# Attention and expert block on one core: another order for the head, and the last batch's normaliser made on VectorE

**Trace summary.** How to read it: one execution, slowest core, us unless ns; L and a number is a source line. 1 busy time by engine, 2 the same in 40 slices (tenths; PEclk the granted TensorE clock), 3 DMA queues, 4 the chain that set the end, 5 groups by cost and what they waited for, 6 DMA issues and landing times.

```text
span 375.4 us, 6525 instructions
## 1 busy us (share of the span) xinstructions
PE 341.1 (91%) x2066; PEld 200.7 (53%) x2066; DVE 264.8 (71%) x468; ACT 192.2 (51%) x377; POOL 192.7 (51%) x160
## 2 busy tenths in 40 slices
PE   6577696999999999999999999989999998799996
PEld 6464463333434434454534444433345488599995
DVE  0446756578779889948979966978983674374854
ACT  2314363464774765745755755556767552155331
POOL 9100939736598498595598687744455500000000
PEclk9858998999999999999999999999999999699999
DMA  8996527970317326323452451640722407000000
GB/s 210 231 276 234 170 65 157 229 152 1 100 48 23 84 66 22 67 85 14 14 146 10 15 146 4 22 137 11 25 86 9 16 2 24 3 2 2 25 2 24
DMA packets 16778, 27.75 MB, mean 74 GB/s; under 512 B 5478, under 2 KB 12198, under 8 KB 16624
## 3 DMA queue, kind: packets, MB, share of 16 engines
q1 hardware_dynamic: 16752, 27.43, 40.6%
HBM read 17.99 MB, written 0.46 MB: 49 GB/s over the span
## 4 chain that ended last, share of the span: by engine, by line
PE 67%; DVE 16%; DMA 7%; issue 4%; ACT 2%; SPq 1%; DVEq 0%; POOL 0%; ACTq 0%; POOLq 0%
PE bank L1080 17%; PE bank L1206 9%; DVE mx_part L721 7%; PE bank L1055 7%; PE bank L1177 7%; PE bank L1207 7%; PE bank L1099 5%; PE bank L1191 4%; DMA x_sb<-in_x 3%; DMA recip<-recip_row 3%; DVE G L747 2%; PE bank L1021 2%; DMA G<-in_w_exp 2%; PE bank L1043 1%; PE bank L1032 1%
## 5 line engine op out<-in xcount | busy, mean ns | idle before, releaser
L415 POOL TENSOR_TENSOR G<-G 125x448 f32<-125x448 f32 x96 | 121.4, 1287 | 72.0 <-ACT G L605 72.0
L605 ACT ACTIVATE G<-bank 125x448 f32<-125x448 f32 x192 | 100.4, 545 | 81.3 <-PE bank L1207 79.2
L721 DVE TENSOR_REDUCE mx_part<-bank 128x1 f32<-128x500 f32 x168 | 105.9, 670 | 40.8 <-PE bank L1055 40.8
L1080 PE MATMUL bank<-G,V 125*64 125x448 f32 x384 | 82.8, 552 | 0.0
L1206 PE MATMUL bank<-Q_hi,K_both 128*125 128x448 f16 (+1 forms) x192 | 71.1, 370 | 1.6 <-ACT Q_lo L470 0.9
L1055 PE MATMUL bank<-K_both,Q_hi 128*128 128x500 f16 x168 | 60.5, 377 | 13.0 <-DVE mx_part L721 11.9
L1207 PE MATMUL bank<-Q_lo,K_hi 128*125 128x448 f16 (+1 forms) x192 | 67.8, 353 | 0.0
L747 DVE TENSOR_TENSOR G<-G 125x448 f32<-125x448 f32 x64 | 58.7, 938 | 4.7 <-ACT G L605 4.7
L1206 PEld LDWEIGHTS bank<-Q_hi,K_both 128*125 128x125 f16 x192 | 26.1, 136 | 39.8 <-issue 22.4
L1080 PEld LDWEIGHTS bank<-G,V 125*64 125x64 f32 x384 | 23.2, 136 | 35.5 <-issue 22.3
L1177 PE MATMUL bank<-kv,W 128*128 128x224 f16 x384 | 39.3, 259 | 0.0
(11 more groups left out here) (116 smaller groups left out, 356.1 us busy)
## 6 DMA issues: line engine op xcount, KB each, us to landing
G<-in_w_exp SPq DMA_DIRECT2D x8, 768.0 KB, 6.0
V<-roped SPq DMA_DIRECT2D x8, 336.0 KB
W<-in_wq SPq DMA_DIRECT2D x4, 512.0 KB, 13.8
W<-in_wo SPq DMA_DIRECT2D x1, 2048.0 KB, 8.4
recip<-recip_row SPq DMA_DIRECT2D x16, 112.0 KB, 7.9
kv<-in_ctx SPq DMA_DIRECT2D x1, 1680.0 KB
W<-in_kcq SPq DMA_DIRECT2D x2, 768.0 KB, 10.2
K_hi<-K_both SPq DMA_DIRECT2D x8, 187.5 KB, 6.1
```

Of the source, the lines that this page charges most:

```text
L415: nc.gpsimd.tensor_tensor(to, a, Pr[:, (2 * t + j) % RING, :], ALU.add).then_inc(pool_added, 1)
L605: nc.scalar.activation(Pr[:, k % RING, :], ST[k % 3][0:KP, 0:HALF], ACT.Exp, scale=1.0 / QS)\
L721: nc.vector.tensor_reduce(mx_part[:, r, q:q + 1], MX[(c + i) % 2][:, 0:MXC], X_AXIS, ALU.max).then_inc(mx_read, 1)
L1080: last = nc.tensor.matmul(PV[64 * j:64 * j + 64, 0:HALF], V[c % 2][:, t, :], Pr[:, (2 * t + j) % RING, :], start=(t == 0), stop=(t == KT_N ...
```

**Starting point.**

- median of 3 runs: 378.61 us (377.39 to 379.95)
- profiled execution: 377.2 us, span 375.4 us
- mean granted TensorE clock: 0.968 of full speed
- TensorE matmul busy: 341.1 us (91% of the span)
- VectorE busy: 264.8 us (71%)
- ScalarE busy: 192.2 us (51%)
- GpSimd busy: 192.7 us (51%)
- chain that ended last: TensorE 67%, VectorE 16%, DMA 7%, issue 4%, ScalarE 2%

**Reference program.**

```python
h = layernorm(x)
q_big = einsum('bshk,hkq->bshq', (h @ Wq.T).reshape(b, s, 16, 128), w_kc_q)
kv_rope = kv_c * cos + rotate_half(kv_c) * sin
q_r = einsum('bshq,hqr->bhsr', q_big, W_qr)
k_r = einsum('bld,hdr->bhlr', kv_rope, W_kr)
attn = softmax(einsum('bhsr,bhlr->bhsl', q_r, k_r))
ctx_c = einsum('bhsl,bld->bhsd', attn, kv_rope)
x = x + einsum('bhsd,hkd->bshk', ctx_c, w_kc_kv).reshape(b, s, 2048) @ Wo.T
h = layernorm(x)
# shared expert, and 7 routed experts of which each token takes the best 3
x = x + shared(h) + sum_e w_e(h) * expert_e(h)   # expert: (silu(h @ w1) * (h @ wg)) @ w2
```

**Modification.** On ScalarE and VectorE the copies of stages 1 and 2 are split in halves: the first half comes before the normalisation of x, the second half after the copies of x's transposes; TensorE transposes x between the two halves. Nine extra matmuls of the identity stand before the wait for x, and four after the second half. In the queries, stage 3 of the second half moves ahead of the first two chunks and stage 4 ahead of the next two; the first two `q_rest` go ahead of chunk 6, the other six behind every second chunk. Two of the eight `vf` go into the head, behind the last chunk, with PSUM banks of their own. For the last batch, VectorE takes the reciprocal of all 448 sums straight from PSUM, without the copy and the three DMA steps, and scales the context in iteration u = 0; `TAIL_AT` falls from 3 to 2, and the first `down` waits for the reciprocal, as it writes the same bank.

```diff
--- before.py
+++ after.py
@@ constants
-VF_AT = range(4, 4 + 2 * PAIRS, 2)
+VF_FIRST = 2
+VF_AT = range(4, 4 + 2 * (PAIRS - VF_FIRST), 2)
 NORM_AT = 16
-TAIL_AT = 3
+TAIL_AT = 2
@@ build
+        def vf_bank(p):
+
+            return banks[5 - p] if p < VF_FIRST else AUX[p % 2]
@@ sync
             batches(sp, body)
-            normaliser(0, 7)
@@ scalar
             for p in range(0, PAIRS, 2):
                 fold(0, p)
+            def fold_half(part):
+                for s in (1, 2):
+                    for p in part[0::2]:
+                        fold(s, p)
+
+            fold_half(HALVES[0])
             act.wait_ge(var_ready, 1)
             nc.scalar.activation(std[:], rstd[:], ACT.Sqrt).then_inc(std_ready, 1)
             nc.scalar.preload_act_table(ACT.Exp)
-            for part in HALVES:
-                for s in (1, 2):
-                    for p in part[0::2]:
-                        fold(s, p)
             for i in (0, 2):
                 act.wait_ge(xt_made, i + 1)
                 copy(xnT[:, :, TP * i:TP * i + TP], banks[i][:, 0:2 * TP].rearrange("p (c n) -> p c n", c=2))\
                     .then_inc(xt_act, 1)
+            fold_half(HALVES[1])
             k_hi(0, 0)
...
                 act.wait_ge(vf_made, p + 1)
-                copy(VF[:, p], AUX[p % 2][:, 0:DM]).then_inc(vf_ready, 1)
-
+                copy(VF[:, p], vf_bank(p)[:, 0:DM]).then_inc(vf_ready, 1)
+
+            for p in range(VF_FIRST):
+                save_vf(p)
             for j in range(2):
                 m_row(0, 0, j, MX)
...
                 nc.scalar.activation(silu_sb, banks[2 * (u % UPS)][:, 0:4 * TP], ACT.Silu, scale=1.0 / WS).then_inc(silu_done, 1)
-                if u == 0:
-                    save_sums(0, 7)
@@ vector
-            dve.wait_ge(in_x, 16)
-            norm(range(TT))
-            for part in HALVES:
+            def fold_half(part):
                 for s in (1, 2):
                     for p in part[1::2]:
                         fold(s, p)
+
+            fold_half(HALVES[0])
+            dve.wait_ge(in_x, 16)
+            norm(range(TT))
             normalise(range(TT), 0, xn1)
...
+            fold_half(HALVES[1])
...
+            def last_context():
+
+                dve.wait_ge(sum_made, BATCH)
+                nc.vector.reciprocal(recip[:], AUX[0][:, 0:HALF]).then_inc(last_recip, 1)
+                dve.wait_ge(last_recip, 1)
+                dve.wait_ge(ctx_saved, BATCH)
+                nc.vector.tensor_tensor(ctxT[:, :, SEQ:2 * SEQ], ctx_raw[:].rearrange("p (h s) -> p h s", h=PAIRS),
+                                        recip[:].rearrange("p (h s) -> p h s", h=PAIRS), ALU.mult).then_inc(ctx_ready, 1)
...
             spread_two(0)
-            first_row(0)
-            first_row(1)
-            for i, s in ((2, 3), (3, 4)):
+            for i, s in ((0, 3), (2, 4)):
                 for p in HALVES[1][1::2]:
                     fold(s, p)
                 first_row(i)
+                first_row(i + 1)
             spread_two(1)
...
-                if u == 1:
-                    reciprocals(0, 7)
...
-                if u == TAIL_AT:
-                    context(0, 7)
+                if u == 0:
+                    last_context()
                 if u == TAIL_AT + 1:
                     residual(TT - 1)
@@ tensor
-            for i in range(WARM_UP):
-                nc.tensor.matmul(banks[7][:, 0:128], ident[:], ident[:], start=True, stop=True)
+            def keep_warm(times):
+
+                for i in range(times):
+                    nc.tensor.matmul(banks[7][:, 0:128], ident[:], ident[:], start=True, stop=True)
+
+            keep_warm(WARM_UP)
...
                 for p in part:
                     folded(1, p)
                     nc.tensor.transpose(banks[p][:, 0:128], A2T[:, p, :], ident[:]).then_inc(fold_made, 1)
-            pe.wait_ge(xn_ready, 1)
-            for i in range(TT):
-                folded(2, i)
-                for c in range(2):
-                    last = nc.tensor.transpose(banks[i][:, TP * c:TP * c + TP], xn1[:, i, 128 * c:128 * c + 128],
-                                               ident[0:TP, 0:TP])
-                last.then_inc(xt_made, 1)
+                if half == 0:
+                    folded(0, PAIRS - 1)
+                    keep_warm(WARM_UP)
+                    pe.wait_ge(xn_ready, 1)
+                    for i in range(TT):
+                        folded(2, i)
+                        for c in range(2):
+                            last = nc.tensor.transpose(banks[i][:, TP * c:TP * c + TP], xn1[:, i, 128 * c:128 * c + 128],
+                                                       ident[0:TP, 0:TP])
+                        last.then_inc(xt_made, 1)
+            folded(2, PAIRS - 1)
+            keep_warm(WARM_UP // 2)
...
             q_two(0)
+            fold3(1)
             first_row(0)
             first_row(1)
-            fold3(1)
+            fold4(1)
             first_row(2)
-            fold4(1)
             first_row(3)
             q_two(1)
             first_row(4)
             first_row(5)
+            q_rest(0)
+            q_rest(1)
             for i in range(2 * MXQ, CHUNKS):
                 first_row(i)
                 f = i - 2 * MXQ
-                if f < PAIRS:
-                    q_rest(f)
+                if f % 2 == 1 and 2 + f // 2 < PAIRS:
+                    q_rest(2 + f // 2)
             pe.wait_ge(q_staged, PAIRS)
+            for p in range(VF_FIRST):
+                vf(p)
             m_row(0, 0, MX)
...
             pe.wait_ge(ctx_saved, BATCH)
-            pe.wait_ge(sum_saved, BATCH)
             for u in range(2 * EXPERTS):
                 if u == TAIL_AT:
                     project(0, 7, range(PAIRS))
...
+                if u == 0:
+                    pe.wait_ge(last_recip, 1)
                 down(u)
```

More of the change, by code:

```diff
@@ L213, in build @@
             sem(n) for n in ("st_made", "exp_done", "pv_done", "ctx_saved", "dve_added", "pool_added"))
-        sum_merged, w_hi_ready, w_lo_ready, sum_made, sum_saved, sum_thin, recip_done, recip_rowed, recip_wide, ctx_ready, proj_made, x1_ready = (
-            sem(n) for n in ("sum_merged", "w_hi_ready", "w_lo_ready", "sum_made", "sum_saved", "sum_thin", "recip_done", "recip_rowed", "recip_wide",
+        sum_merged, w_hi_ready, w_lo_ready, sum_made, sum_saved, sum_thin, recip_done, recip_rowed, recip_wide, last_recip, ctx_ready, proj_made, x1_ready = (
+            sem(n) for n in ("sum_merged", "w_hi_ready", "w_lo_ready", "sum_made", "sum_saved", "sum_thin", "recip_done", "recip_rowed", "recip_wide", "last_recip",
                              "ctx_ready", "proj_made", "x1_ready"))
@@ L613, in body @@
                     if first(n, c) and k - 1 in VF_AT:
-                        save_vf(VF_AT.index(k - 1))
+                        save_vf(VF_FIRST + VF_AT.index(k - 1))
                     if k in high_at(c):
@@ L1028, in vf @@
                     pe.wait_ge(in_vfold, 32)
-                if p >= 2:
+                if p >= VF_FIRST + 2:
                     pe.wait_ge(vf_ready, p - 1)
                 for j in range(2):
-                    last = nc.tensor.matmul(AUX[p % 2][64 * j:64 * j + 64, 0:DM], Kckv[:, p + PAIRS * j, :],
+                    last = nc.tensor.matmul(vf_bank(p)[64 * j:64 * j + 64, 0:DM], Kckv[:, p + PAIRS * j, :],
                                             WoT[:, p + PAIRS * j, :], start=True, stop=True)
@@ L1238, in body @@
                     if first(n, c) and k in VF_AT:
-                        vf(VF_AT.index(k))
+                        vf(VF_FIRST + VF_AT.index(k))
                     if k == 21 and has_next(n, c):
```

**Effect.** The edit saved 4.3% of the run time.

The kernel took 360.78 us (median of four runs, 359.79 to 362.45) against 378.38 for the kernel before (377.39 to 379.95), 17.6 us less. The ratio on record is 0.957, 95% interval 0.953 to 0.961, which is 16.3 us; it is not the quotient of the two medians, 0.9535. The profiled execution of the changed kernel took 362.45 us with a span of 360.1. The predicted time was 363.5, with a range of 359 to 370.

A forecast was written before the change was run, and what follows sets the result against it. TensorE was taken to bound the kernel almost everywhere, the change acting where it waits or runs at half clock; 4 + 4.5 + 1.2 + 1.3 + 4.7 = 15.7 us, 15 kept, giving 363.5 us, range 359 to 370.

The forecast's parts named there:

- the fold term: Fold stage: first half's copies ahead of x's normalisation, plus warm matmuls, shorten half-clock TensorE work; counted 4 us.
- the terms for the queries and VF products: Query stage and batch 0: 4.5 us from filled waits, 1.2 for two VF products, 1.3 for maxima's transposition and K transposes.
- Queries: counted 4.5 and 1.3 us: Query stage: 4.5 us from products placed in waits and alternated with chunks; 1.3 for maxima's transposition and K transposes at full clock.
- VF products: counted 1.2 us: Batch 0: two VF products taken out, 0.58 us each in the chain of waits, 1.2 us gained.
- Tail: counted 4.7 us net: Last normaliser: removing its DMA round trip is worth 6.8 us, less some 2.1 that down 0 waits for the reciprocal.
- The two terms of the gain: Tail: TensorE's 3.7 us idle gone, and projection about 3.5 us instead of 6.7 at half clock; together 6.8.
- The step that missed: Tail: wide reciprocal at about 8 ns a value, some 3.7 us for 448; down 0 waits some 2.1 us.
- The feared way to be slower: Folds and tail: late x delays the second half, reciprocal holds VectorE until the clock falls; 383 us, slower given 0.01.

**Why the prediction was right, and what it was off by.**

**Main cause.** The kernel became 17.6 us faster by the medians (378.38 to 360.78), 16.3 by the recorded ratio (0.957, 0.953 to 0.961), and three parts make it up. Undone one at a time, in kernels that keep the other two, the order of the queries (with two VF products taken out of batch 0) costs 8.5 us, the last normaliser 4.0 and the order of the folds 2.7, together 15.2 of the 16.3. These come from the ratios 0.9795, 0.9675 and 0.9641, each with an interval of about 0.006 either way, so each cost is uncertain by some 2.5 us or more (an estimate from these intervals). The traces show that the parts are independent: with the folds undone their stage takes 24.55 us instead of 19.27, with the queries undone theirs takes 27.99 instead of 20.65, with the normaliser undone the experts take 72.9 instead of 69.0, and each time the other two stages keep their lengths within 0.05 us.

The largest single cause is the query order: with the old one, TensorE waited 3.09 us for VectorE behind the second half of the first queries, then alternated one chunk with one product while VectorE idled 0.66 us in each round, and left VectorE's last reductions without a product beside them. VectorE in the kernel before (start, us, line, idle before):

```profile
47.48 0.68 DVE L721 TENSOR_REDUCE mx_part<-bank 128x1 f32<-128x500 f32 x1 [0.66 <-PE bank L1055]
...
56.87 4.19 DVE L721 TENSOR_REDUCE mx_part<-bank 128x1 f32<-128x500 f32 x7 [0.66 <-PE bank L1055]
```

and in the changed kernel, with two chunks to a product:

```profile
47.47 1.26 DVE L731 TENSOR_REDUCE mx_part<-bank 128x1 f32<-128x500 f32 x2 [0.29 <-PE bank L1080]
```

Between the first finished queries and the maxima the changed kernel takes 20.65 us for 26.29.

That the sum came out near the measured time is in part luck: by the timed runs the fold term was too large (2.7 us for 4), and the terms for the queries and VF products too small (8.5 for 7.0).

**Folds: counted 4 us, 5.1 in the traces, 2.7 by the run with the old order put back; the waits and the clock were as foreseen, what they cost stays open.** The prediction said that TensorE waits because ScalarE sits in the wait for x's variance, and that the clock then stays at half. Four traces separate the two, from the first product of stage 1 to the first finished queries: 24.40 us before, 22.90 with nine warm matmuls added to the kernel before, 23.40 with the new order but no warm matmuls, 19.27 with both. In these executions neither is worth much alone (1.5 and 1.0 us): with the old order the copies still wait for ScalarE, and with the new order alone TensorE sits idle for 4.23 us before x's transposes and runs them, and the second half, at half clock. The timed runs do not bear this out: the nine warm matmuls alone made the kernel before 2.2 us faster (ratio 0.9942, 0.9917 to 0.9968), and leaving the warm matmuls out of the changed kernel cost 0.4 us by the ratios and 1.1 by the medians, within the spread. So it is not shown that the gain needs both. One execution is a thin base here: three traces with the folds of the changed kernel have 19.26 to 19.27 us for the stage, and a fourth, where the clock fell, has 20.87.

**Queries: counted 4.5 and 1.3 us, 5.6 and 0.9 in the traces.** Right in kind; with the VF products the prediction had 7.0 us for this part, the traces of the kernel before and the changed one have 8.4, and the run with the old order has 8.5. Two things were not seen. Some 1.6 us of the 3.09 us wait were one copy that ran beside GpSimd's rope (an estimate from the copies' durations): 1.85 us where the same copy with GpSimd idle takes 0.21. In the changed kernel it took 0.95, beside a shorter GpSimd instruction, and TensorE had two products to run meanwhile. And in the old order the wait can cost the clock too: with the old query order put back the next product took 2.30 us instead of 1.29, which the trace of the kernel before did not show.

**VF products: counted 1.2 us, of which one trace shows 0.9.** With all eight back in batch 0 the batches took 236.3 us against 235.4. The time (ratio 0.959 for 0.957) can't tell that from nothing. The rest of the 1.9 us by which the batches shrank isn't accounted for by them; with the old query order, where `m_row` and the first scores ran at half clock as well, the batches took 237.4 us, as before; no run shows whether the clock is the reason.

**Tail: counted 4.7 us net, 5.2 in the traces, 4.0 by the run with the old normaliser put back.** The two terms of the gain were right (idle 3.7 us, projection 6.7 to 3.6). With the wait that the changed kernel shows they make 5.7; the other 0.5 isn't accounted for. The step that missed is the reciprocal: extended at 8 ns a value from rows of four and seven values it was to take 3.7 us and hold `down` for 2.1; it took 2.95 us, 6.6 ns a value, and `down` waited 1.13. VectorE's multiplication behind it, of the same 448 columns, takes 0.63 us, so the wide reciprocal, which reads PSUM, is dear, by a factor of 4.7. The Trainium skill, "VectorE: DVE Perf Modes", section "First, the fixed hardware budget", says that `Reciprocal` is an iterative divide with a repeat count of 8. The trace agrees that it is far slower than a multiplication, but if each repeat took a cycle of the page's 0.96 GHz, 448 columns would take 3.73 us (an estimate from that page), and 2.95 were measured.

**The feared way to be slower did not come.** It was that x lands late and holds up the second half of the folds, and that the reciprocal holds VectorE until the clock falls. x had landed when its statistics could start (17.48 us, right behind the folds' copies; in the four other traces with this order at 14.23 to 14.68 us, also without a wait), and the granted clock was 1.00 beside the reciprocal. The 383 us that the prediction named for this do not follow from its own terms: two parts that each end 4 us over, with the 7.0 us of the queries and VF products still gained, would make about 380. The early start of the batches wasn't given back either: they took 235.4 us, against 237.3 before.

**What to carry to other kernels.**

In an in-order queue, look for the engine that sits in a wait which the next engine doesn't need, and move that wait behind the work that is wanted; then fill what idle time is left on TensorE, since the clock of the work behind it can fall too (x's transposes took 1.73 us behind 4.23 us idle, for 0.98). Put spare products in the measured waits and alternate them at the rate of the engine that is slower, rather than one to one. Before a DMA round trip is replaced by computing on the wide form, price the wide operation: here 2.95 us of VectorE were cheaper than a round trip of 15.6 us (305.18 to 320.78 in the trace before), because only 1.1 of them fell on TensorE, where the round trip left 3.65 us idle and a projection at half clock behind it.

**What the runs showed of the hardware that was not expected.**

A small copy on VectorE can take as long as the GpSimd instruction beside it. All four copies of `Q_hi` are 64 x 224 in fp16; durations in ns, least, median and most, in the kernel before and in the changed kernel:

```profile
L796 DVE COPY Q_hi<-Q_hi x4: 213/283/1854, 35.9 to 43.0; 64x224 f16<-64x224 f16 x4
```

```profile
L815 DVE COPY Q_hi<-Q_hi x4: 211/294/948, 34.2 to 40.3; 64x224 f16<-64x224 f16 x4
```

The slow one of the kernel before ran from 43.02 us on, beside a GpSimd addition from SBUF of 1.80 us that began at 43.00; that of the changed kernel came beside a shorter one, of 0.99 us. GpSimd's rows, first in the kernel before, then in the changed kernel:

```profile
43.00 1.80 POOL L395 TENSOR_TENSOR roped<-roped,rot 125x768 f32<-125x768 f32 x1
```

```profile
40.18 0.99 POOL L397 TENSOR_TENSOR rot<-kv,cs 125x384 f32<-125x384 f32 x1
```

In both kernels the slow copy ends within 0.1 us of the GpSimd instruction, and the two fast ones in each, at 0.21 us, ran while GpSimd was idle. The Trainium skill, "SBUF — State Buffer", section "Who interferes with whom", states that such a copy can take the port pair that VectorE shares with GpSimd, and that whoever comes second is blocked for the whole instruction. These rows agree with that.

The clock after a short wait isn't the same from run to run. With the same code, TensorE idle for 2.18 us before x's transposes kept its clock in the changed kernel (0.98 us for the transposes, granted clock 1.00) and lost it with all VF products back in batch 0 (idle 2.17 us, transposes 1.61 us, granted clock 0.50 behind them); the wait of 3.09 us among the queries kept it in the kernel before (next product 1.29 us), and lost it with the old query order put back into the changed kernel (2.30 us) and in the kernel before with nine warm matmuls (2.45 us). A gain that rests on the clock is read from several traces, not from one.
